# A new order of the eight steps of an attention head, with the maxima two heads ahead

## The chip, the cores and the metric

The kernel runs on the eight cores of one Trainium2 chip. Each core computes half of the tokens of one batch element on its own; the cores exchange nothing. The metric is device time in microseconds of the slowest core.

## The reference, cut to what matters

One transformer block with adaptive modulation: x has 4 batches of 1024 tokens with 512 channels, attention has 16 heads of 32 channels, the inner layer 2048.

```python
mod = silu(c) @ ada_w.T + ada_b                      # six vectors of 512 a batch
shift1, scale1, gate1, shift2, scale2, gate2 = split(mod, 6)
h = layernorm(x) * (1 + scale1) + shift1
q, k, v = split_heads(h @ qkv_w.T + qkv_b)           # 16 heads of 32
attn = where(mask, q @ k.T * 32 ** -0.5, -1e9)
x = x + gate1 * (softmax(attn) @ v @ proj_w.T + proj_b)
h = layernorm(x) * (1 + scale2) + shift2
x = x + gate2 * (gelu(h @ fc1_w.T + fc1_b) @ fc2_w.T + fc2_b)
```

## The kernel before, in words

Each core has 512 queries (QT = 4 tiles of 128) and 1024 keys (TT = 8 tiles). Products of float32 accuracy are made of float32r parts: a value is split into a high and a low half, and three products are summed. For the scores, the three products are stacked along the contraction: 96 rows of a stack (`q_st`, `k_st`) hold high and low halves of queries and keys for one head, a 97th the mask, and two more the negative maximum of each query's scores in two halves.

A head therefore goes through two score stages. `query_scores(i, qt)` makes the scores of one tile of queries against all keys (two products of 512 columns into the two banks of `s_tile[qt % 2]`), and VectorE takes the maximum of each row (`maximum`). When four maxima are there, `turn_maxima` turns them into rows on TensorE (into `s_tile[1]`), VectorE copies them out in two halves (`turn_out`, L808 and L810), and SyncE copies the rows into the stack (`load_max_rows`). Later, `key_scores(i, kt)` makes the scores again with keys on the partitions, now with the maximum subtracted; ScalarE takes the exponential (L638); `weigh` multiplies four tiles of exponentials with the values on four column strips of the array; GpSimd sums the exponentials for the denominators in three instructions a head (L476, L479, L482), after the fourth, sixth and eighth exponential.

Heads form four groups of four. The queries and keys of a group are made in "pieces" of twelve products (L1071). Group 0 and most of group 1 come before the heads; the other pieces fill the heads 0, 2, 3, 4, 6, 7 and 8 (`FILL`), in the steps of `FILL_SLOTS`. ScalarE and VectorE split a piece into halves and SyncE stacks them. The late weights of the pieces are split by ScalarE (high half) and by VectorE (`wqk_low`, L861). Heads 5, 9 and 13 also finish a group (`FINISH_AT`): sums of denominators with a matrix of ones (L1187), the joining of the column strips (L1199), then division (L889). SyncE spreads the denominators of groups 0 and 1 through memory and back as inverses. Heads 14 and 15 begin the output projection (L1209), with weights that VectorE multiplies by the gate (L946).

Every engine has its instructions in an order written by hand, and semaphores between them; nothing is reordered at run time. In head i TensorE does the key scores of head i and the query scores of head i + 2 (`LEAD`). The numbered steps below are the eight values of `kt` plus one. SyncE starts all transfers, in the order of its own program; a wait there holds all transfers behind it.

Of the kernel before, what the change touches and what calls it, by code (L numbers as in the profile page):

```python
# [48 lines left out]
FILL_SLOTS = {2: (0, 3), 4: (3, 4), 6: (7, 2), 7: (9, 3)}  # L49
# [4 lines left out]
GATES_AT = 4  # L54
MODS_AT = 3
QUERIES_AT = {g: i for i, (g, c) in FILL.items() if c == 0}
KEYS_AT = {g: i for i, (g, c) in FILL.items() if c == 2}
SCORE_SLOTS = {1: 1, 2: 2, 4: 3}
PROJECT_FROM = 14
# [24 lines left out]
def block_kernel(nc, x, cond_t, mask, ada, ada_b, wqk, qk_b, wv, v_b, wproj, proj_b, wfc1, fc1_b, wfc2, fc2_b, out):  # L84
# [4 lines left out]
    with ExitStack() as ctx:  # L89
# [102 lines left out]
        def piece_place(g, c):  # L192

            return fill_bank[:, :] if g else big_banks[(0, 1, 0)[c]]

# [59 lines left out]
        def _(sp):  # L255
# [101 lines left out]
            for i in range(HEADS):  # L357
# [4 lines left out]
                if i + 1 < HEADS:  # L362
                    load_max_rows(i + 1)
                if i == 0:

# [6 lines left out]
                if i == GATES_AT:  # L372
# [135 lines left out]
        def _(act):  # L508
# [118 lines left out]
            for i in range(HEADS):  # L627
                for kt in range(TT):
# [10 lines left out]
                    if kt == 2 and i - 1 in FILL and FILL[i - 1][1] == 0:  # L639
# [62 lines left out]
        def _(dve):  # L702
# [64 lines left out]
            def queries_full(g):  # L767
# [5 lines left out]
                nc.vector.scalar_tensor_tensor(out=q_full[:, :], in0=piece_place(g, 0), scalar=qk_bias[:, g, 0:1], in1=mask_q[:, :],  # L773
                                               op0=ALU.add, op1=ALU.mult).then_inc(q_full_ready, 1)

            def queries_split(g):
# [7 lines left out]
                nc.vector.tensor_tensor(q_lo[:, :], q_full[:, :], q_hi[:, :].bitcast(F32), ALU.subtract).then_inc(q_lo_ready, 1)  # L784
# [61 lines left out]
            for i in range(LEAD):  # L846
# [7 lines left out]
                else:  # L854
                    keys_low(1, 1)
# [13 lines left out]
            def invert_late(g):  # L869
# [5 lines left out]
                else:  # L875
                    dve.wait_ge(den_copied, g + 1)
                nc.vector.transpose(turned_sums, st_bank[0][:, :] if g == G - 1 else den_inv[:, g % 2, :]).then_inc(blocks_turned, 1)
# [26 lines left out]
            for i in range(HEADS):  # L904
                ahead = i + LEAD
                filled = FILL.get(i - 1)
                if i == GATES_AT:

                    dve.wait_ge(gates_turned, 1)
                    dve.wait_ge(turned, i + 2)  # L910
                    nc.vector.tensor_copy(gate_rows[:, :], s_tile[1][0:2 * KT, P:2 * P]).then_inc(gate_rows_ready, 1)
                if i + 1 < HEADS:
                    turn_out(i + 1)
# [27 lines left out]
                if i == PROJECT_FROM:  # L941
# [3 lines left out]
                    for g in range(G):  # L945
                        nc.vector.tensor_tensor(w_proj[:, g, :], w_proj[:, g, :], gates[:, 0, :], ALU.mult).then_inc(wproj_gated, 1)  # L946
                    invert_late(G - 2)
# [91 lines left out]
        def _(pe):  # L1039
# [52 lines left out]
            def query_scores(i, qt):  # L1092
# [85 lines left out]
            def denominators(g):  # L1178

                pe.wait_ge(parts_summed, HG * (g + 1))  # L1180
                if g <= 1:
                    pe.wait_ge(q_full_ready, g + 3)
                else:
                    pe.wait_ge(joined_copied, g)
                for part in range(2):
                    for h in range(HG):
# [227 lines left out]
```

## Time and profile before

| what | us |
|---|---|
| median of 3 runs (329.07 to 330.11) | 330.11 |
| the profiled execution, its own time | 333.54 |
| span of its slowest core (core 3; cores 324.6 to 331.8) | 331.8 |
| TensorE busy | 298.1 (90%) |
| VectorE busy | 208.3 (63%) |
| GpSimd busy | 199.1 (60%) |
| ScalarE busy | 156.6 (47%) |

The busy times are of the whole span. The heads run from about 76 to 222 us of it; before them lie the modulation, the first norm and the first pieces, after them the projection, the second norm and the inner layer. In the profile PE is TensorE's product, PEld its load of weights, DVE is VectorE, ACT ScalarE, POOL GpSimd, SPq the transfers that SyncE starts.

### The profile page before, as it was taken

How to read it: one execution, taken by the hardware profiler on the slowest of the kernel's cores; microseconds unless marked ns; L12 is line 12 of the kernel's file. 1: busy time of each engine (PE TensorE's matmuls, PEld its weight loads, DVE VectorE, ACT ScalarE, POOL GpSimd, SP SyncE). 2: the span in 40 equal slices, each digit the busy share in tenths (PEclk: the TensorE clock that was granted, in tenths of full speed). 3: DMA queues.
4: the chain of work that ended last, by engine and by line, in shares of the span. 5: the costliest groups of instructions: out<-in, count | busy, mean ns of one | idle time of the engine just before them, and what ended most of it. 6: DMA issues, size and time to landing. Idle time of an engine off the chain costs nothing.

```text
span 331.8 us, 3945 instructions; the slowest of 8 cores (324.6 to 331.8 us)
## 1 busy us (share of the span) xinstructions
PE 298.1 (90%) x1367; PEld 189.1 (57%) x1367; DVE 208.3 (63%) x285; ACT 156.6 (47%) x285; POOL 199.1 (60%) x119
## 2 busy tenths in 40 slices
PE   2088995998889999899999999999799999999995
PEld 2056783776445563564534433332388888888884
DVE  5698864597676767966667786905645971502524
ACT  1537803524746656565566768663537403204000
POOL 5344162920878776989969999999001994420600
PEclk9997999899999999999999999999999999999999
DMA  6997499510371174202624660015300303000002
GB/s 150 257 314 218 92 272 210 156 64 9 96 174 23 60 180 117 58 18 64 146 71 114 209 232 16 0 36 222 124 1 2 124 6 125 0 0 0 2 32 95
DMA packets 12774, 33.91 MB, mean 102 GB/s; under 512 B 3625, under 2 KB 4161, under 8 KB 11471
## 3 DMA queue, kind: packets, MB, share of 16 engines
q1 hardware_dynamic: 12754, 33.65, 35.9%
q8 instruction: 11, 0.18, 0.2%
q14 instruction: 9, 0.07, 0.1%
HBM read 22.98 MB, written 1.09 MB: 73 GB/s over the span
## 4 chain that ended last, share of the span: by engine, by line
PE 73%; DVE 8%; SPq 4%; DMA 4%; ACT 2%; issue 2%; DVEq 0%
PE s_tile L1335 13%; PE st_bank L1121 10%; PE pv_bank L1134 8%; PE s_tile L1106 8%; PE fill_bank L1071 7%; PE st_bank L1328 5%; DMA k_st<-k_lo 4%; PE s_tile L1209 4%; PE s_tile L1328 3%; SPq L292 3%; PE fill_bank L1328 2%; PE pv_bank L1328 2%; PE fill_bank L1089 2%; PE fill_bank L1187 2%; PE s_tile L1089 2%
## 5 line engine op out<-in xcount | busy, mean ns | idle before, releaser
L638 ACT ACTIVATE probs<-st_bank 128x512 f32<-128x512 f32 x128 | 72.1, 600 | 51.8 <-PE st_bank L1121 50.5
L802 DVE TENSOR_REDUCE neg_max<-s_tile 128x1 f32<-128x1024 f32 x64 | 75.6, 1209 | 6.8 <-PE s_tile L1106 6.8
L468 POOL TENSOR_TENSOR w_lo<-raw,w_hi 128x512 fp32r<-128x512 f32 x32 | 42.8, 1369 | 49.2 <-DVE w_hi L902 49.2
L1121 PE MATMUL st_bank<-q_st,k_st 99*128 99x512 f32 x128 | 53.8, 463 | 0.3 <-ACT probs L638 0.3
L476 POOL TENSOR_TENSOR sum_p<-probs 128x1024 f32<-128x1024 f32 x15 | 36.2, 2411 | 28.2 <-ACT probs L638 28.1
L1106 PE MATMUL s_tile<-k_st,q_st 97*128 97x512 f32 x128 | 42.1, 415 | 6.6 <-DMA k_st<-k_lo 3.0
L1121 PEld LDWEIGHTS st_bank<-q_st,k_st 99*128 99x128 f32 x128 | 23.7, 188 | 34.9 <-ACT probs L638 24.7
L482 POOL TENSOR_TENSOR sum_p<-sum_p,probs 128x1024 f32<-128x1024 f32 x15 | 36.7, 2448 | 1.2
L479 POOL TENSOR_TENSOR sum_p<-sum_p,probs 128x1024 f32<-128x1024 f32 x15 | 36.1, 2407 | 1.6 <-ACT probs L638 0.6
L1134 PE MATMUL pv_bank<-probs,v_tok 128*32 128x512 f32 x256 | 34.9, 603 | 0.5
L1106 PEld LDWEIGHTS s_tile<-k_st,q_st 97*128 97x128 f32 x128 | 22.0, 189 | 15.0 <-DVE neg_max L802 4.0
L1335 PE MATMUL s_tile<-w_hi,u_lo 128*128 128x512 f32 x64 | 24.9, 389 | 0.0
L1335 PE MATMUL s_tile<-w_hi,u_hi 128*128 128x512 f32 x64 | 24.9, 389 | 0.0
L1335 PE MATMUL s_tile<-w_lo,u_hi 128*128 128x512 f32 x64 | 24.9, 389 | 0.0
L808 DVE CAST max_rows<-s_tile 4x128 fp32r<-4x128 f32 x16 | 4.4, 278 | 28.5 <-PE s_tile L1112 28.5
L902 DVE CAST w_hi<-raw 128x512 fp32r<-128x512 f32 x20 | 21.3, 1128 | 0.0
L444 POOL TENSOR_TENSOR ada_buf<-ada_buf,silu_bc 128x512 f32<-128x512 f32 x11 | 13.9, 1303 | 8.5 <-DMA ada_buf<-in_ada 8.5
L698 ACT ACTIVATE u_hi<-st_bank,fc_bias 128x512 fp32r<-128x512 f32 x6 | 4.1, 690 | 29.2 <-PE st_bank L1328 29.2
L1017 DVE TENSOR_TENSOR u_lo<-st_bank,u_hi 128x512 fp32r<-128x512 f32 x6 | 4.0, 687 | 19.5 <-ACT st_bank L699 19.5
L1209 PE MATMUL s_tile<-w_proj,attn 128*128 128x512 f32 x32 | 15.8, 601 | 0.4 <-DVE attn L957 0.4
L1071 PE MATMUL fill_bank<-h_hi,wqk_hi 128*128 128x512 f32 x36 | 14.9, 414 | 0.0
L1071 PE MATMUL fill_bank<-h_hi,wqk_lo 128*128 128x512 f32 x36 | 14.3, 398 | 0.0
(216 smaller groups left out, 567.9 us busy)
## 6 DMA issues: line engine op xcount, KB each, us to landing
raw<-in_wfc SPq DMA_DIRECT2D x8, 1024.0 KB, 5.1
ada_buf<-in_ada SPq DMA_DIRECT2D x8, 512.0 KB, 11.1
k_st<-k_hi SPq DMA_DIRECT2D x32, 128.0 KB, 2.9
wqk_raw<-in_wqk SPq DMA_DIRECT2D x4, 512.0 KB, 8.6
q_st<-q_hi SPq DMA_DIRECT2D x32, 64.0 KB, 2.0
k_st<-k_lo SPq DMA_DIRECT2D x16, 128.0 KB, 3.0
x_own<-in_x SPq DMA_DIRECT2D x2, 512.0 KB, 8.3
x_rest<-in_x SPq DMA_DIRECT2D x2, 512.0 KB, 14.9
```

The source lines that it names most:

```text
L468: nc.gpsimd.tensor_tensor(lo[:, cols], raw[:, cols], hi[:, cols].bitcast(F32), ALU.subtract).then_inc(mlp_lo_ready, 1)
L476: nc.gpsimd.tensor_tensor(even_odd, probs[:, i % 2, 0:2, :], probs[:, i % 2, 2:4, :], ALU.add).then_inc(first_added, 1)
L479: nc.gpsimd.tensor_tensor(even_odd, even_odd, probs[:, i % 2, 4:6, :], ALU.add).then_inc(second_added, 1)
L482: nc.gpsimd.tensor_tensor(even_odd, even_odd, probs[:, i % 2, 6:8, :], ALU.add).then_inc(parts_summed, 1)
L638: nc.scalar.activation(probs[:, i % 2, kt, :], st_bank[kt % 2][:, :], ACT.Exp).then_inc(exp_done, 1)
L802: nc.vector.tensor_reduce(neg_max[:, i, qt:qt + 1], s_tile[qt % 2][:, :], AX_X, ALU.max, negate=True).then_inc(max_ready, 1)
L1071: last = nc.tensor.matmul(piece_place(g, c), w, h, start=n == 0, stop=n == len(products) - 1)
L1106: last = nc.tensor.matmul(s_tile[qt % 2][:, half * N:(half + 1) * N], q_st[buf][0:MAX_ROW, h, qt * P:(qt + 1) * P], k_st[buf][0:MAX_ROW, h ...
L1121: nc.tensor.matmul(st_bank[kt % 2][:, :], k_st[buf][0:ROWS, h, kt * P:(kt + 1) * P], q_st[buf][0:ROWS, h, :], start=True, stop=True).then_ ...
L1134: last = nc.tensor.matmul(pv_bank[j * HD:(j + 1) * HD, :], v_tok[:, kt, i * HD:(i + 1) * HD], probs[:, i % 2, kt, :], start=quad == 0, sto ...
L1328: last = nc.tensor.matmul(bank, w[c % 2][:, j, k, :], h[:, k, :], start=k == 0 and n == 0, stop=k == KT - 1 and n == TERMS - 1)
L1335: last = nc.tensor.matmul(big_banks[t], u[:, c % 2, j, t * P:(t + 1) * P], w[c % 2][:, j, :], start=c == 0 and j == 0 and n == 0, stop=c = ...
```

## The change

It gives the eight steps of a head another content. Query scores: tile 0 ahead of the steps and tiles 1, 2, 3 in steps 1, 3 and 4 (before 2, 3 and 5). Weighings: of the last head's second half in step 2 (as before), of this head's first half in step 6 (before 7). A piece: four products in each of steps 5, 7 and 8 (before three, four, two, three in steps 3, 5, 7, 8). The sums of denominators come in two parts in steps 4 and 5 (before one block in step 3).

The maxima of head i + 2 are turned at the end of step 8 of head i instead of at the start of head i + 1, which is the same place of TensorE's order except for the end of the first stage, where VectorE now copies head 1's turned maxima ahead of `keys_low(1, 1)`. On VectorE `turn_out(i + 2)` follows the four maxima in head i, and the splits of late weights, the inversion, the division, the gates and the modulation follow `turn_out`; before, they stood between the first and the second maximum. On SyncE `load_max_rows(i + 2)` stands at the end of head i's transfers; before, `load_max_rows(i + 1)` stood at their beginning. Late queries stay in their bank instead of going to `q_full`.

```diff
-FILL_SLOTS = {2: (0, 3), 4: (3, 4), 6: (7, 2), 7: (9, 3)}
+FILL_SLOTS = {4: (0, 4), 6: (4, 4), 7: (8, 4)}
...
-GATES_AT = 4
-MODS_AT = 3
+GATES_AT = 3
+MODS_AT = 2
-SCORE_SLOTS = {1: 1, 2: 2, 4: 3}
-PROJECT_FROM = 14
+SCORE_SLOTS = {0: 1, 2: 2, 3: 3}
+REST_AT, HALF_AT, TURN_AT = 1, 5, 7
+ONES_AT = {3: 0, 4: 1}
+JOIN_AT = 6
+PROJECT_FROM = 13
-RESIDUAL_SLOTS = {(HEADS - 1, 3): 0, (HEADS - 1, 5): 1}
+RESIDUAL_SLOTS = {(HEADS - 1, 3): 0, (HEADS - 1, 6): 1}
-PROJECT_SLOTS = [(HEADS - 2, kt) for kt in range(3, TT)] + [(HEADS - 1, kt) for kt in (0, 2, 4, 7)]
+PROJECT_SLOTS = [(HEADS - 2, kt) for kt in (2, 3, 4, 6, 7)] + [(HEADS - 1, kt) for kt in (0, 2, 4, 7)]
+        def full_queries(g):
+            return q_full[:, :] if g < 2 else piece_place(g, 0)
```

On SyncE:

```diff
-                if i + 1 < HEADS:
-                    load_max_rows(i + 1)
                 if i == 0:
+                    load_max_rows(1)
...
-                if i == GATES_AT:
+                if i == GATES_AT + 1:
...
+                if i + LEAD < HEADS:
+                    load_max_rows(i + LEAD)
```

On ScalarE:

```diff
-                        nc.scalar.activation(q_hi[:, :], q_full[:, :], ACT.Copy).then_inc(q_late_hi_ready, 1)
-                    if kt == 4 and i >= 1:
+                        nc.scalar.activation(q_hi[:, :], full_queries(g), ACT.Copy).then_inc(q_late_hi_ready, 1)
+                    if kt == 3 and i >= 1:
                         copy_partial(i - 1)
-                    if kt == 4 and i in FINISH_AT:
+                    if kt == 5 and i in FINISH_AT:
                         copy_denominators(FINISH_AT[i])
```

On VectorE:

```diff
-                nc.vector.tensor_tensor(q_lo[:, :], q_full[:, :], q_hi[:, :].bitcast(F32), ALU.subtract).then_inc(q_lo_ready, 1)
+                nc.vector.tensor_tensor(q_lo[:, :], full_queries(g), q_hi[:, :].bitcast(F32), ALU.subtract).then_inc(q_lo_ready, 1)
...
                 else:
+                    turn_out(1)
                     keys_low(1, 1)
...
-                if i + 1 < HEADS:
-                    turn_out(i + 1)
                 if ahead < HEADS:
                     maximum(ahead, 0)
...
                 elif filled:
                     queries_full(filled[0])
+                if ahead < HEADS:
+                    for qt in range(1, QT):
+                        maximum(ahead, qt)
+                        if qt == 1 and filled and filled[1] == 0:
+                            queries_split(filled[0])
+                    turn_out(ahead)
                 for n in range(2):
                     if i - n in WEIGHTS_AT:
                         wqk_low(WEIGHTS_AT[i - n], n)
...
-                if ahead < HEADS:
-                    for qt in range(1, QT):
-                        maximum(ahead, qt)
-                        if qt == 1 and filled and filled[1] == 0:
-                            queries_split(filled[0])
+                if i == GATES_AT:
+
+                    dve.wait_ge(gates_turned, 1)
+                    nc.vector.tensor_copy(gate_rows[:, :], s_tile[1][0:2 * KT, P:2 * P]).then_inc(gate_rows_ready, 1)
```

On TensorE, in `query_scores`:

```diff
+                if qt == 1 and i == GATES_AT + LEAD + 1:
+                    pe.wait_ge(gate_rows_ready, 1)
```

On TensorE, before the first part of `denominators`, and in the loop over heads and steps:

```diff
-                    pe.wait_ge(q_full_ready, g + 3)
+                        pe.wait_ge(q_lo_ready, g + 3)
...
                     if kt in SCORE_SLOTS and ahead < HEADS:
                         query_scores(ahead, SCORE_SLOTS[kt])
-                    if kt == 1 and i >= 1:
+                    if kt == REST_AT and i >= 1:
                         weigh(i - 1, 1)
-                    if kt == 6:
+                    if kt == HALF_AT:
                         weigh(i, 0)
...
+                    if i in FINISH_AT:
+                        if kt in ONES_AT:
+                            denominators(FINISH_AT[i], ONES_AT[kt])
+                        if kt == JOIN_AT:
+                            join_partials(FINISH_AT[i])
+                    if kt == TURN_AT and ahead < HEADS:
+                        if i == GATES_AT:
+                            pe.wait_ge(max_ready, QT * (ahead + 1))
+                            pe.wait_ge(gates_ready, 1)
+                            nc.tensor.transpose(s_tile[1][0:2 * KT, P:2 * P], mod[:, 4 * KT:6 * KT], ident[:, :]).then_inc(gates_turned, 1)
+                        turn_maxima(ahead)
```

## Rows read from the trace of the kernel before

**Rows 1.** The page's chain that ended last: shares of the span by engine.

```profile
PE 73%; DVE 8%; SPq 4%; DMA 4%; ACT 2%; issue 2%; DVEq 0%
```

**Rows 2.** Six heads: length; busy (count) of PE, PEld, DVE, ACT, POOL; clock, DMA.

```profile
104.25:113.33 9.08, 9.08 (x46) 5.36 (x45) 7.17 (x9) 5.62 (x11) 7.16 (x4) 1.00 0.17 58
113.33:122.80 9.47, 9.35 (x48) 5.45 (x47) 6.03 (x8) 5.64 (x11) 7.16 (x4) 1.00 0.46 117
122.80:132.67 9.87, 9.79 (x58) 3.79 (x57) 7.73 (x9) 6.39 (x13) 6.60 (x4) 1.00 0.57 137
132.67:143.02 10.35, 9.43 (x47) 5.33 (x46) 7.67 (x7) 5.81 (x11) 9.90 (x5) 1.00 0.19 47
...
152.10:161.89 9.79, 9.33 (x46) 5.29 (x45) 7.12 (x8) 5.63 (x11) 9.39 (x5) 1.00 0.57 133
...
171.76:178.80 7.04, 6.95 (x35) 3.12 (x33) 5.23 (x6) 5.22 (x10) 6.96 (x4) 1.00 0.28 69
```

**Rows 3.** Timeline of TensorE's products: start, length, line, count.

```profile
95.25 0.73 PE L1106 MATMUL s_tile<-k_st,q_st 97*128 97x512 f32 x2 [1.31 <-DMA k_st<-k_lo]
...
99.34 0.63 PE L1121 MATMUL st_bank<-q_st,k_st 99*128 99x512 f32 x2
...
104.25 0.27 PE L1112 MATMUL s_tile<-ident,neg_max 128*4 128x128 f32 x1
...
104.82 0.63 PE L1121 MATMUL st_bank<-q_st,k_st 99*128 99x512 f32 x2
105.29 0.70 PE L1106 MATMUL s_tile<-k_st,q_st 97*128 97x512 f32 x2
105.92 1.06 PE L1134 MATMUL pv_bank<-probs,v_tok 128*32 128x512 f32 x8
...
109.36 0.40 PE L1071 MATMUL fill_bank<-h_hi,wqk_lo 128*128 128x512 f32 x1
...
110.28 0.63 PE L1121 MATMUL st_bank<-q_st,k_st 99*128 99x512 f32 x2
```

**Rows 4.** Timeline of VectorE, around four places.

```profile
77.32 0.75 DVE L792 SCALAR_TENSOR_TENSOR k_lo<-fill_bank,qk_bias,k_hi 128x512 fp32r<-128x512 f32 x1 [1.63 <-ACT k_hi L559]
...
104.86 0.28 DVE L810 TENSOR_TENSOR max_rows<-s_tile,max_rows 4x128 f32<-4x128 f32 x1
105.07 1.20 DVE L802 TENSOR_REDUCE neg_max<-s_tile 128x1 f32<-128x1024 f32 x1
...
134.63 2.65 DVE L861 TENSOR_TENSOR wqk_lo<-wqk_raw,wqk_hi 128x512 fp32r<-128x512 f32 x1
...
154.72 1.45 DVE L889 TENSOR_TENSOR attn<-attn,den_inv 128x512 f32<-128x512 f32 x1
```

**Rows 5.** Timeline of GpSimd, in heads 2, 5, 6 and 8.

```profile
100.44 2.38 POOL L476 TENSOR_TENSOR sum_p<-probs 128x1024 f32<-128x1024 f32 x1 [2.66 <-ACT probs L638]
...
131.89 2.38 POOL L479 TENSOR_TENSOR sum_p<-sum_p,probs 128x1024 f32<-128x1024 f32 x1
134.35 2.39 POOL L482 TENSOR_TENSOR sum_p<-sum_p,probs 128x1024 f32<-128x1024 f32 x1
136.69 1.72 POOL L486 TENSOR_TENSOR proj_bias<-proj_bias,gates 128x512 f32<-128x512 f32 x1
...
155.58 1.72 POOL L490 TENSOR_TENSOR x_own<-x_own,proj_bias 128x512 f32<-128x512 f32 x1
```

**Rows 6.** Timeline of the transfers that SyncE starts.

```profile
78.60 1.19 SPq L320 DMA_DIRECT2D q_st<-max_rows  x2
...
179.02 0.43 SPq L355 DMA_DIRECT2D raw<-in_wfc  x1
...
181.02 0.42 SPq L400 DMA_DIRECT2D inv_dram<-den_cols  x1
...
184.59 1.71 SPq L403 DMA_DIRECT2D den_inv<-inv_dram  x4
```

**Rows 7.** Timeline of ScalarE in head 5.

```profile
126.50 0.62 ACT L645 ACTIVATE q_hi<-q_full 128x512 fp32r<-128x512 f32 x1
```

More of the change, by code:

```diff
@@ L772, in queries_full @@
                         dve.wait_ge(stack_loaded[h], 6 * 16 * g)
-                nc.vector.scalar_tensor_tensor(out=q_full[:, :], in0=piece_place(g, 0), scalar=qk_bias[:, g, 0:1], in1=mask_q[:, :],
+                nc.vector.scalar_tensor_tensor(out=full_queries(g), in0=piece_place(g, 0), scalar=qk_bias[:, g, 0:1], in1=mask_q[:, :],
                                                op0=ALU.add, op1=ALU.mult).then_inc(q_full_ready, 1)
@@ L876, in invert_late @@
                     dve.wait_ge(den_copied, g + 1)
+                    dve.wait_ge(attn_ready, G - 2)
                 nc.vector.transpose(turned_sums, st_bank[0][:, :] if g == G - 1 else den_inv[:, g % 2, :]).then_inc(blocks_turned, 1)
@@ L906, in _ @@
                 filled = FILL.get(i - 1)
[L907 to L911, printed above, removed]
-                if i + 1 < HEADS:
-                    turn_out(i + 1)
                 if ahead < HEADS:
@@ L946, in _ @@
                         nc.vector.tensor_tensor(w_proj[:, g, :], w_proj[:, g, :], gates[:, 0, :], ALU.mult).then_inc(wproj_gated, 1)
+                if i == PROJECT_FROM + 1:
                     invert_late(G - 2)
@@ L1176, in join_tail_sum, with denominators @@
                                  start=True, stop=True).then_inc(den_full, 1)
-            def denominators(g):
-                pe.wait_ge(parts_summed, HG * (g + 1))
-                if g <= 1:
-                    pe.wait_ge(q_full_ready, g + 3)
[L1183 to L1186, printed above, removed]
-                        last = nc.tensor.matmul(fill_bank[h * HD:(h + 1) * HD, :], ones[:, :], sum_p[:, (HG * g + h) % PARTIALS, part, :],
-                                                start=part == 0, stop=part == 1)
-                last.then_inc(den_full, 1)
+            def denominators(g, part):
+                if part == 0:
+                    pe.wait_ge(parts_summed, HG * (g + 1))
+                    if g <= 1:
+                        pe.wait_ge(q_lo_ready, g + 3)
+                    else:
+                        pe.wait_ge(joined_copied, g)
+                for h in range(HG):
+                    last = nc.tensor.matmul(fill_bank[h * HD:(h + 1) * HD, :], ones[:, :], sum_p[:, (HG * g + h) % PARTIALS, part, :],
+                                            start=part == 0, stop=part == 1)
+                if part == 1:
+                    last.then_inc(den_full, 1)
             def join_partials(g):
@@ L1248, in _ @@
                     piece(1, 1)
+                    turn_maxima(1)
             def fill(i, kt):
@@ L1265, in _ @@
                 ahead = i + LEAD
-                if i + 1 < HEADS:
-                    pe.wait_ge(max_ready, QT * (i + 2))
-                    if i == GATES_AT:
-                        pe.wait_ge(gates_ready, 1)
-                        nc.tensor.transpose(s_tile[1][0:2 * KT, P:2 * P], mod[:, 4 * KT:6 * KT], ident[:, :]).then_inc(gates_turned, 1)
-                    turn_maxima(i + 1)
                 if ahead < HEADS:
@@ L1285, in _ @@
                         fill(i, kt)
-                    if kt == 2 and i in FINISH_AT:
-                        denominators(FINISH_AT[i])
-                    if kt == 6 and i in FINISH_AT:
-                        join_partials(FINISH_AT[i])
+                    if i in FINISH_AT:
[9 more added lines that the diff above has]
+                        turn_maxima(ahead)
                     if (i, kt) in PROJECT_SLOTS:
```

## The prediction

> **What bounds the kernel now.** I read three views in this order. The chain of waits says that TensorE carries 73% of the path to the end [rows 1]. The table of stretches, cut at each turning of maxima, gives the length of every head: 9.08 us for a head that also computes a piece (head 3; head 7 has the same, heads 4, 6 and 8 take 9.47, 10.35 and 9.79), 9.87 for one that finishes a group (head 5; head 9 the same, head 13 9.92), 7.04 for each of the bare heads 10 to 12 [rows 2]. In head 3 TensorE is busy 9.08 of 9.08, so a plan that only reorders wins nothing there; what it can win is the 0.92 and 0.46 that TensorE idles in heads 6 and 8 and the stalls that bare heads hide in their products. The timelines then give the steps. Let T be the start of the turning of maxima that opens a head. In head 3 T is 104.25 and the second score pair, Q1, starts at T+1.04 [rows 3]. Q1 is not free to start earlier: VectorE's second copy of the turned maxima ends at T+0.89 [rows 4], and Q1 follows that by 0.15.
>
> **A head in the new plan, walked through.** Prices from head 3 [rows 3]: the first pair Q0 is through and K0 starts at T+0.57; two key products take 0.47, so K is 0.235; a score pair costs the same 0.47; a weighing holds the array for about 1.0 (its eight products show 1.06), and I allow 0.1 on entering and 0.1 on leaving it; four piece products take 0.92. Q1 now stands ahead of K1, so it is due at T+0.80 and waits until T+1.04: 0.2 that the old place behind K1 hid. From there: K1 1.51, first weighing 1.84, K2 2.84, Q2 3.17, K3 3.64, Q3 3.9, K4 4.4, four piece products to 5.6, K5, second weighing 5.9, K6, four, K7 8.2, four, next T at 9.3. A bare head runs to 6.9. Moving Q3 and the weighings forward gains nothing where TensorE was full, and maxima that come out earlier still wait for a turning that stands last.
>
> **What decides: VectorE's order.** The old order did the split of the late weights and the division between the first and second maximum of a head; the new one does them after the copy of the turned maxima, which is at T+0.9 of the next head, in front of that head's first maximum. Their price: the split that began at 134.63 took 2.65 us. GpSimd's sum in progress ran from 134.35 to 136.74, and the split ended at 137.28, 0.54 later; GpSimd's next instruction took 1.72. The division of 154.72 ended at 156.17, just 0.6 after GpSimd began its next instruction at 155.58 [rows 4, 5]. So an instruction whose operands all lie in SBUF ends about 0.55 after GpSimd's current one. The maxima, which read a bank, take 1.20 [rows 4]. The Trainium skill says why ("SBUF — State Buffer", section "SBUF: two separate sides"): the two engines share a pair of ports under an exclusive lock, held for a whole instruction; these rows agree. By its condition the low half of the late queries, which the change lets read a bank, would never wait for GpSimd, and heads 5 and 9 would keep the price of item 5; as a locked instruction it could add one sum, 2.4, to each.
>
> Where is GpSimd at T+0.9? The first sum of a head begins 1.1 after K3 starts (99.34 and 100.44 in head 2 [rows 3, 5]), so at T+4.75; it takes 2.38 and the next can start 2.46 after it (131.89 and 134.35). The third runs from about T'+0.2 to T'+2.65, T' being the next head's T. After heads 5, 9 and 13, whose last key product stands behind the joining, it waits for the last exponential and runs T'+0.75 to T'+3.15. The late instruction asks at T'+0.9, is granted at 2.65 and ends at 3.2; the first maximum ends at 4.35; Q2, due at 3.17, waits until 4.45 (+1.3), and Q3 waits for the second maximum, +0.35, or +1.0 where a key split stands between the two. In the old plan the second maximum was due only at T+4.6.
>
> **The sum**, against the heads of [rows 2]:
> 1. Start. Head 1's turned maxima were copied behind a key split that waited 1.63 for ScalarE [rows 4]; now they go ahead of it, at 76.7 by head 3's 0.3 after the turning. SyncE's unbroken chain of issues, which begins with their rows at 78.60 and ends with the stack of keys whose landing held the scores at 95.25 [rows 3, 6], starts 1.28 earlier: −1.3. Heads 0 and 1 hide under it. Bounds −1.6 and 0.
> 2. Head 2: the first late split, mostly in the shade of that wait: +0.5.
> 3. Heads 3, 4, 6, 7, 8 at 9.3 instead of 47.77 together: −1.3; the gates' turning, now in head 3, and their copy, which Q1 of head 4 awaits: +0.3.
> 4. Late instructions ahead of heads 3 (split and modulation, 2.3), 6 (split; the third sum ends at 3.15, so 1.7 and 0.35: 2.05) and 7 (split, 2.0), the small reciprocal ahead of head 8 (0.2): +6.5.
> 5. Heads 5 and 9. The sums of denominators now await the low half of the queries instead of the full ones. The high half ended at 127.12 in the old head 5, T+4.32 [rows 7]; K2 comes 0.2 later in the new plan, the low half takes 0.7: T+5.3, where the step is due at 4.6. A head of 10.5 instead of 9.87: +1.2 for both. In head 9 the division stands ahead of the first maximum too: +1.7.
> 6. Heads 10 to 12 at 6.9: −0.4.
> 7. Head 13, SyncE. Its maxima's rows stood ahead of the spread of inverted denominators and now stand behind it. The columns are inverted at T+1.1 of head 12; the store releases SyncE 1.5 later at the least, four loads are issued in 1.7, then the projection's 1 MB at T+4.3, then the rows by T+6, due at T+7.5. The small store issued at 181.02, 2.0 after a 1 MB load, let SyncE go on only at 184.59, 5.6 after that load [rows 6]. In the same way the rows land at T+9.9: 2.5 late, of which head 13 wins back 0.4: +2.1. Bounds 0 (they land as soon as issued) and 3.5 (the store is slow as well).
> 8. Head 14: the division, then the gated projection weights, from T+0.9; the third sum holds both until T+3.15. First weights at T+4.4; the first projection, a step earlier than before, is due at T+2.6: +1.8.
> The total is +11.2, of which the lock (items 2, 5's 1.7, 8 and 6.3 of 4) is 10.3, between 0 and 13. Moved at no cost: copies of partial sums and denominators (ScalarE is busy 5.6 of 9.08 us [rows 2]; without that cover 0.5 a head), the residual a step later, the gates' store, the denominators in two parts (0.2, in items 5 and 7). Queries written in place in their bank are the same instruction.
>
> The profiled execution took 333.54 (span 331.8), the median of the runs is 330.11; +11.2 gives 344.7 there, so **341** as a median.
>
> **Rivals.**
> A. In half the places a boundary between two sums falls near T+0.9, as ScalarE and the residuals shift them: half of the lock, total +6, 336. Against: a head longer than three sums (7.4) lets GpSimd start at the exponential each time, so the phase repeats.
> B. The other side: GpSimd's third sum starts after VectorE's request, and VectorE goes first. It decides if the late instruction ends before T+1.95, for then the first maximum is out before Q2 is due; the lock's 10.3 go and +0.9 is left: 331, no slower; 329 where item 7 is at its lower bound too. For: after heads 5, 9 and 13 the sum starts at T+0.75, close to the request. Against: in the other places it starts 0.7 before it.
> C. Head 13's rows land in time though a megabyte stands before them: total +8.7, 338.8. The Trainium skill ("DMA: Bandwidth & Descriptors", section "Queues, rings and completion order") says that completion is not first in, first out for one issuer, by which they could; but each ring is taken in order. The store of 181.02 speaks for the wait.
> D. It gets worse: a second lock (modulation behind the split, weights behind the division), 2.4 each time: two of them give 346.
>
> **How the numbers follow.** The sum, 337 to 345, with C inside it: 0.62 (C 0.2 of that). A, 333 to 337: 0.16. B: 0.12, of which faster 0.07, same 0.05. D: 0.10. The range is 331 to 345.5; it leaves out D and half of B. About 0.3% (1 us) is what this kernel's runs can tell from no change: faster 0.07, same 0.05, slower 0.88.
>
> **What would show it.** Right: heads 3, 7 and 9 of 11 to 12 us; Q2 and Q3 waiting for maxima, 1 to 1.7 and 0.35 to 1.0; splits and divisions that begin just after a copy of turned maxima and last 1.5 to 2.5; the denominators' first products waiting 0.7 for the low queries; K0 of head 13 held by a DMA; the first projection waiting for weights. Wrong: late instructions of 0.6 to 0.7 us, or heads 3 and 7 of 9.3 or less. The prediction falls if the third sum starts after T+0.9, or if VectorE's instruction gets in ahead of it.

## The result, and the profile after

The changed kernel takes 353.77 us (median of 4 runs, 352.94 to 355.06) where the kernel before takes 330.11: a ratio of 1.067 with a 95% interval of 1.063 to 1.072. The forecast was 341 with a range of 331 to 345.5. The sign was right, the size was half of what came, and the range missed it.

The profiled execution took 353.11, the span of its slowest core (core 4) 351.3. On the chips that ran the experiments some cores stood at a granted clock of 0.81 through most of the heads, with every kernel, the one before too; experiments are therefore compared by the spans of the cores with a mean granted clock above 0.953 (the undisturbed ones), given as their median and number. For the kernel before this is 326.3 us (226 spans, 323.1 to 332.4; 326.0 to 326.4 on each of the three chips), for the changed one, run before the experiments and not beside them, 347.1 (32 spans, 340.6 to 353.3). The expectations give times of the slowest core, which lie above such medians: 330.11 against 326.3 before, 353.77 against 347.1 after the change.

The chain of waits answers to [rows 1]:

```profile
PE 71%; DVE 11%; DMA 7%; issue 4%; SPq 3%; ACT 2%; DVEq 0%
```

The waits for VectorE and for transfers have grown, TensorE is still the path. The table of stretches answers to [rows 2]: heads 0, 3, 5, 6, 7, 9, 13 and 14 of core 4 (length, busy time and count of PE, PEld, DVE, ACT, POOL, granted clock, DMA share, GB/s; head 14 up to the weighing in the second step of head 15):

```profile
69.87:80.83 10.96, 10.11 (x38) 6.04 (x37) 5.85 (x7) 5.36 (x9) 4.76 (x2) 0.84 0.25 56
98.85:112.12 13.27, 11.35 (x47) 6.42 (x46) 8.15 (x10) 5.96 (x10) 7.23 (x4) 0.87 0.12 40
121.69:132.70 11.01, 10.15 (x59) 3.54 (x58) 6.43 (x8) 6.46 (x12) 5.56 (x4) 1.00 0.60 145
132.70:142.94 10.24, 9.76 (x46) 5.29 (x45) 6.64 (x7) 6.25 (x11) 10.08 (x5) 1.00 0.11 25
142.94:156.38 13.44, 11.26 (x47) 6.34 (x46) 8.44 (x8) 5.95 (x10) 9.30 (x5) 0.87 0.00 1
165.83:179.93 14.10, 12.18 (x58) 3.68 (x57) 8.70 (x9) 5.65 (x10) 7.15 (x5) 0.88 0.58 135
200.77:217.96 17.19, 14.85 (x59) 5.05 (x57) 5.37 (x6) 7.76 (x14) 9.18 (x5) 0.70 0.46 171
217.96:233.06 15.10, 12.23 (x40) 5.04 (x38) 9.87 (x11) 8.78 (x16) 10.61 (x5) 0.89 0.00 0
```

The clock column is what to see. It read 1.00 in every row of [rows 2]; here it is below 1.00 in six of these eight heads, and in them TensorE is also busier for about the same work: 11.35 us in head 3, against 9.87 on a core whose clock stayed at 1.00 (core 3, below) and 9.08 before. The timeline of TensorE in head 3 shows where it happens:

```profile
101.76 0.49 PE L1131 MATMUL st_bank<-q_st,k_st 99*128 99x512 f32 x1
103.28 0.74 PE L1116 MATMUL s_tile<-k_st,q_st 97*128 97x512 f32 x2 [1.03 <-DVE neg_max L809]
103.86 0.40 PE L1131 MATMUL st_bank<-q_st,k_st 99*128 99x512 f32 x1
105.07 1.22 PE L1116 MATMUL s_tile<-k_st,q_st 97*128 97x512 f32 x2 [0.82 <-DVE neg_max L809]
106.09 0.63 PE L1131 MATMUL st_bank<-q_st,k_st 99*128 99x512 f32 x1
106.52 0.63 PE L1079 MATMUL fill_bank<-h_hi,wqk_lo 128*128 128x512 f32 x1
106.95 0.63 PE L1079 MATMUL fill_bank<-h_hi,wqk_hi 128*128 128x512 f32 x1
...
109.92 0.40 PE L1079 MATMUL fill_bank<-h_hi,wqk_hi 128*128 128x512 f32 x1
110.17 0.40 PE L1079 MATMUL fill_bank<-h_lo,wqk_hi 128*128 128x512 f32 x1
```

The forecast's waits are there: 1.03 us for the first maximum, 0.82 for the second. Behind them the products of a piece start 0.43 us apart and are shown as 0.63 long; three microseconds later they are 0.25 apart and 0.40 long again. That is TensorE at 1.2 GHz and back at 2.4, a fall of the clock for short. This part was not in the sum.

The late instructions of VectorE, and beside them GpSimd (answers to [rows 4, 5]):

```profile
98.87 2.39 POOL L489 TENSOR_TENSOR sum_p<-sum_p,probs 128x1024 f32<-128x1024 f32 x1
99.68 2.13 DVE L869 TENSOR_TENSOR wqk_lo<-wqk_raw,wqk_hi 128x512 fp32r<-128x512 f32 x1
...
132.22 2.38 POOL L486 TENSOR_TENSOR sum_p<-sum_p,probs 128x1024 f32<-128x1024 f32 x1
133.53 1.63 DVE L869 TENSOR_TENSOR wqk_lo<-wqk_raw,wqk_hi 128x512 fp32r<-128x512 f32 x1
...
219.93 2.68 POOL L489 TENSOR_TENSOR sum_p<-sum_p,probs 128x1024 f32<-128x1024 f32 x1
220.32 4.64 DVE L953 TENSOR_TENSOR w_proj<-w_proj,gates 128x512 f32<-128x512 f32 x4
```

The split of 99.68 ends at 101.81, 0.55 after GpSimd's third sum, as foreseen. The one of 133.53 ends 0.56 after the second sum: in head 5 GpSimd had started a sum later, since the two-part denominators free its buffers later.

Head 13, on TensorE and on SyncE's queue (answers to [rows 6]):

```profile
194.92 0.33 SPq L405 DMA_DIRECT2D inv_dram<-den_cols  x1
196.32 1.72 SPq L408 DMA_DIRECT2D den_inv<-inv_dram  x4
198.08 0.42 SPq L414 DMA_DIRECT2D w_proj<-in_wproj  x1
198.55 1.20 SPq L326 DMA_DIRECT2D q_st<-max_rows  x2
...
203.84 0.79 PE L1131 MATMUL st_bank<-q_st,k_st 99*128 99x512 f32 x1 [2.34 <-DMA q_st<-max_rows]
```

The rows are issued behind the projection's megabyte and land about 5.3 us later. TensorE waits 2.34 us and goes on at the lower clock: the same product takes 0.79 here and 0.49 at 101.76.

The same waits do not bring the fall on every core. Heads 3, 9 and 13 of core 3 of the same execution, where the maxima were as late and the rows of head 13 were waited for 1.67 us:

```profile
97.37:109.15 11.78, 9.87 (x47) 5.36 (x46) 8.04 (x10) 5.96 (x10) 7.26 (x4) 1.00 0.14 46
162.90:175.42 12.52, 10.62 (x59) 3.52 (x58) 8.68 (x9) 5.65 (x10) 7.15 (x5) 1.00 0.54 127
196.27:208.52 12.25, 10.29 (x58) 3.59 (x57) 5.18 (x6) 7.77 (x14) 9.20 (x5) 1.00 0.59 224
```

A fall costs 1.49 us in head 3 (13.27 against 11.78) and 1.58 in head 9 (14.10 against 12.52); on core 1 head 9 takes 16.85 at 0.70, 4.33 more. Head 13 of core 4 takes 4.94 more than that of core 3, of which 0.67 is the longer wait. Of the eight cores, one shows a fall in head 0, five in head 3, all in head 7, two in head 9, three in head 13. In head 3 the waits are alike on all eight (0.99 to 1.03, then 0.81 or 0.82). In head 13 the three cores that fell had waited 2.34 to 2.71 us and the other five 1.66 to 1.98; the length alone does not decide, as in experiment 10 a wait of 1.71 brought a fall there too (core 3, 13.78 us at 0.88).

### The profile page after: what moved, and what is told of

It reads as the page before. It is cut to its first block, busy times and chain, and to the rows that moved or that the text cites. A ratio compares the mean times of both kernels' runs of the same rounds, so it can differ in the third digit from the quotient of the medians.

```text
span 351.3 us, 3931 instructions; the slowest of 8 cores (340.6 to 351.3 us)
## 1 busy us (share of the span) xinstructions
PE 314.0 (89%) x1367; PEld 193.0 (55%) x1367; DVE 203.4 (58%) x285; ACT 160.3 (46%) x285; POOL 199.3 (57%) x119
## 3 DMA queue, kind: packets, MB, share of 16 engines
HBM read 22.98 MB, written 1.09 MB: 68 GB/s over the span
## 4 chain that ended last, share of the span: by engine, by line
PE 71%; DVE 11%; DMA 7%; issue 4%; SPq 3%; ACT 2%; DVEq 0%
PE s_tile L1348 12%; PE st_bank L1131 9%; PE fill_bank L1079 7%; PE pv_bank L1144 7%; PE s_tile L1116 6%; PE st_bank L1341 5%; DMA wqk_raw<-in_wqk 4%; PE s_tile L1220 4%; DVE neg_max L809 4%; PE s_tile L1341 3%; PE fill_bank L1197 2%; PE pv_bank L1097 2%; PE fill_bank L1097 2%; PE pv_bank L1341 2%; PE fill_bank L1341 2%
## 5 line engine op out<-in xcount | busy, mean ns | idle before, releaser
L645 ACT ACTIVATE probs<-st_bank 128x512 f32<-128x512 f32 x128 | 75.6, 599 | 72.0 <-PE st_bank L1131 70.5
L1131 PE MATMUL st_bank<-q_st,k_st 99*128 99x512 f32 x128 | 62.3, 495 | 2.7 <-DMA q_st<-max_rows 2.3
L1116 PE MATMUL s_tile<-k_st,q_st 97*128 97x512 f32 x128 | 45.8, 446 | 9.1 <-DVE neg_max L809 8.2
L1131 PEld LDWEIGHTS st_bank<-q_st,k_st 99*128 99x128 f32 x128 | 25.5, 202 | 49.3 <-ACT probs L645 30.5
L1144 PE MATMUL pv_bank<-probs,v_tok 128*32 128x512 f32 x256 | 35.9, 620 | 0.3
L1116 PEld LDWEIGHTS s_tile<-k_st,q_st 97*128 97x128 f32 x128 | 21.9, 199 | 23.0 <-DVE neg_max L809 13.7
L451 POOL TENSOR_TENSOR ada_buf<-ada_buf,silu_bc 128x512 f32<-128x512 f32 x11 | 15.2, 1410 | 12.5 <-DMA ada_buf<-in_ada 12.5
L1220 PE MATMUL s_tile<-w_proj,attn 128*128 128x512 f32 x32 | 17.3, 649 | 2.9 <-issue 2.5
L1079 PE MATMUL fill_bank<-h_hi,wqk_lo 128*128 128x512 f32 x36 | 15.7, 437 | 0.0
```

What stands on the lines that cost most here:

```text
L645: nc.scalar.activation(probs[:, i % 2, kt, :], st_bank[kt % 2][:, :], ACT.Exp).then_inc(exp_done, 1)
L1079: last = nc.tensor.matmul(piece_place(g, c), w, h, start=n == 0, stop=n == len(products) - 1)
L1116: last = nc.tensor.matmul(s_tile[qt % 2][:, half * N:(half + 1) * N], q_st[buf][0:MAX_ROW, h, qt * P:(qt + 1) * P], k_st[buf][0:MAX_ROW, h ...
L1131: nc.tensor.matmul(st_bank[kt % 2][:, :], k_st[buf][0:ROWS, h, kt * P:(kt + 1) * P], q_st[buf][0:ROWS, h, :], start=True, stop=True).then_ ...
L1144: last = nc.tensor.matmul(pv_bank[j * HD:(j + 1) * HD, :], v_tok[:, kt, i * HD:(i + 1) * HD], probs[:, i % 2, kt, :], start=quad == 0, sto ...
```

## The experiments

Theory A: each wait of TensorE for late data costs its own length, and its clock may fall behind it, for 1.5 us or more. Rival B: the waits cost only their length, and the clock falls for another reason.

**1. VectorE's order undone, all but the modulation and the last division.**

```diff
+                for n in range(2):
+                    if i - n in WEIGHTS_AT:
+                        wqk_low(WEIGHTS_AT[i - n], n)
+                for g in SPREAD_AT:
...
+                        invert_columns(g)
...
+                        divide(g)
                 if ahead < HEADS:
                     for qt in range(1, QT):
...
                     turn_out(ahead)
-                for n in range(2):
...
-                        divide(g)
```

> The kernel after with one part undone: VectorE's late instructions (weight splits, inversion, division, gates, modulation) stand again between a head's first and second maximum, not ahead of the first. Everything else is as after. Theory A (the waits of the second, third and fourth query scores for a late maximum each make TensorE's granted clock fall behind them, so a wait costs its own length and again as much or more in products at the lower clock): heads 3, 7, 9 and 14 lose 13.27, 13.44, 14.10 and 15.10 us for about 9.8 to 11.5, the granted clock in them comes back to 1.00, and the time is about 342 us against 353.8 of the kernel after. Rival B (the waits cost only their own length, as the sum on record has it, and the clock falls for another reason): the waits of 1.0 and 0.8 us go, the low clock stays somewhere in these heads, and the time is about 346 to 347.

The modulation was in fact left late, and so were the gates' copy and the gated weights. Measured: 334.8 us (14 spans), 12.3 below the changed kernel. Heads 7 and 9 of core 4 went to 9.48 and 11.00 at clock 1.00, head 3 stayed. What was left late, and what the early scores make of work put back:

```profile
99.82 2.05 DVE L945 TENSOR_TENSOR mod<-mod,mod_bias 128x16 f32<-128x16 f32 x1
...
103.25 0.73 PE L1116 MATMUL s_tile<-k_st,q_st 97*128 97x512 f32 x2 [0.87 <-DVE neg_max L809]
...
195.74 2.71 DVE L898 TENSOR_TENSOR attn<-attn,den_inv 128x512 f32<-128x512 f32 x1
...
199.63 0.73 PE L1116 MATMUL s_tile<-k_st,q_st 97*128 97x512 f32 x2 [1.60 <-DVE neg_max L809]
```

An addition of 128 by 16 elements took 2.05 us in place of the split, at the same spot, and head 3 kept its two waits and its fall (13.21 at 0.87). The wait in head 13 for the rows was gone too, although SyncE's order was that of the change.

**2. SyncE's order undone.**

```diff
+                if i + 1 < HEADS:
+                    load_max_rows(i + 1)
...
-                if i + LEAD < HEADS:
-                    load_max_rows(i + LEAD)
```

> The kernel after with another part undone: SyncE copies the rows of the next head's maxima at the beginning of a head's transfers again, ahead of the spread of inverted denominators and of the projection's megabyte. Everything else is as after. Theory A: the wait of 2.3 us ahead of the first key scores of head 13 goes, and with it the low clock of its next 10 us; head 13 goes from 17.19 to about 10 us, and the time is about 347 against 353.8. Rival B (only the wait goes): head 13 about 14.8, the time about 351.5.

Measured: 348.8 us (14 spans), no gain, and the wait is still there: 3.23 us on core 2.

```profile
197.22 0.42 SPq L415 DMA_DIRECT2D w_proj<-in_wproj  x1
197.69 1.20 SPq L326 DMA_DIRECT2D q_st<-max_rows  x2
...
203.86 0.49 PE L1130 MATMUL st_bank<-q_st,k_st 99*128 99x512 f32 x1 [3.23 <-DMA q_st<-max_rows]
```

Neither theory had this. The end of one head's transfers and the beginning of the next head's are the same place in SyncE's order, so for head 13 the edit moves nothing. In the kernel before, these rows stood behind the megabyte as well, but went out 6.1 us ahead of head 13 (192.88), where the changed kernel has 2.2 (198.55 and 200.77):

```profile
186.34 0.42 SPq L409 DMA_DIRECT2D w_proj<-in_wproj  x1
186.81 1.20 SPq L320 DMA_DIRECT2D q_st<-max_rows  x2
```

What moved is the inversion on VectorE, now behind the turned maxima of the next head, for which SyncE's spread waits. That belongs to VectorE's order.

**3. Both undone.**

> Both parts undone at once: VectorE's order and SyncE's order are those of before; TensorE's new plan of steps, the pieces of four products and ScalarE's copies are as after. Theory A: 335 us, with the granted clock at 1.00 in all heads. Rival B: about 341 to 344, with low clock left in some heads. If it is 330 or less the new plan of steps alone is worth a gain.

Measured: 335.3 us (22 spans), as the first. Nothing came from SyncE's part. Theory A's 1.00 in all heads did not come: head 3, with the modulation still late, fell on three of the four cores that were not at 0.81 (12.74 to 13.23 us at 0.87).

**4. TensorE kept at work in the waits, with float32 products.**

```diff
+                    nc.tensor.matmul(bank, ident[:, :], v_bias[:, :], start=True, stop=True)
...
+                    if (i, kt) == (13, 0):
...
+                        spin(fill_bank[:, :], 9)
                     key_scores(i, kt)
+                    if i in (3, 7, 9) and kt in (2, 3):
...
+                        spin(st_bank[(kt + 1) % 2][:, :], 4 if kt == 2 else 3)
...
                             pe.wait_ge(rows_ready, HEADS)
...
+                            spin(fill_bank[:, :], 10)
```

> The kernel after with nothing undone, but with TensorE kept at work in its waits: products of the identity with a row of biases, whose results nobody reads, stand ahead of the third and fourth query scores of heads 3, 7 and 9 (four and three products of 512 columns), ahead of the first key scores of head 13 (nine) and of the first projection (ten). VectorE's and SyncE's orders and so the late maxima are as after. Theory A (TensorE's idling in the waits makes its clock fall): the waited-for data come as late as before, but the granted clock stays at 1.00 behind them; heads 3, 7 and 9 of about 11.5 instead of 13.3 to 14.1, head 13 of about 12.4 instead of 17.2, the time about 342 to 344. Rival B (the clock falls for another reason than idle time, say for the load of all cores): no gain, 353 to 356, since there is more work and the same waits.

Measured: 361.9 us (22 spans). The float32 products last longer than the waits they were to fill, so the time says nothing: head 3 took 15.44. The clock does: it is 1.00 in the heads 0 to 13 of all eight cores. Head 3 of core 3:

```profile
99.41:114.85 15.44, 15.37 (x61) 8.11 (x60) 8.23 (x10) 5.96 (x10) 7.22 (x4) 1.00 0.11 35
```

**5. The same with short products** (copies of a key score product; the same places and counts).

```diff
+                    nc.tensor.matmul(bank, k_st[i // HG % 2][0:ROWS, i % HG, kt * P:(kt + 1) * P], q_st[i // HG % 2][0:ROWS, i % HG, :], start=True, stop=True)
```

> The kernel after with TensorE kept at work in its waits, now with short products: copies of a key score product whose results nobody reads, four and three ahead of the third and fourth query scores of heads 3, 7 and 9, nine ahead of the first key scores of head 13, ten ahead of the first projection; the expected length of each is 0.23 us where the float32 products of the earlier trial took about 0.9. Theory A: granted clock 1.00 in these heads on every undisturbed core; heads 3, 7, 9 of 11.8, 12.0 and 12.5, head 13 of about 12.5, spans of undisturbed cores about 340 to 342, where the kernel after has 341 to 351. Rival B: falls and spans as in the kernel after.

Measured: 340.4 us (26 spans, 336.2 to 343.5), 6.7 below the changed kernel though it does more work. Heads 3, 7 and 13 of core 1, and the place in head 3 (L1277 are the added products):

```profile
95.82:107.63 11.81, 11.50 (x54) 6.61 (x53) 8.04 (x10) 5.96 (x10) 7.25 (x4) 1.00 0.14 46
138.43:150.37 11.94, 11.42 (x54) 6.52 (x52) 8.32 (x8) 5.96 (x10) 9.33 (x5) 1.00 0.01 2
193.16:205.41 12.25, 12.08 (x67) 5.28 (x66) 5.18 (x6) 7.77 (x14) 9.30 (x5) 1.00 0.62 224
```

```profile
99.06 1.09 PE L1277 MATMUL st_bank<-q_st,k_st 99*128 99x512 f32 x4
100.24 0.73 PE L1116 MATMUL s_tile<-k_st,q_st 97*128 97x512 f32 x2
...
102.83 0.40 PE L1079 MATMUL fill_bank<-h_hi,wqk_lo 128*128 128x512 f32 x1
```

The score pairs start where the maxima let them, at T+4.42 and T+6.21, as in the changed kernel (T+4.43 and T+6.22): the waits are as long, only filled. The piece behind them runs at 0.40 a product. In head 7, where the clock fell on all eight cores, it falls on neither of the two undisturbed cores of this execution; the six others, which stood at 0.81, stay at 0.81, where five of the six such cores of experiment 2 went to 0.73. Head 0, where no product was added, still fell on one of the two (10.97 us at 0.84). On core 5, whose clock had come back to 1.00 just ahead, head 13 fell all the same (15.36 at 0.89): its nine products had ended 1.17 us before the rows came. Two other cores with 0.74 and 0.82 left open there did not fall. A holds for heads 3, 7 and 9: the waits are there, and with TensorE at work in them the clock stays. The Trainium skill ("TensorE: Matmul & The Clock Gate", section "A second HAM failure mode: psum-queue depth-cycling") says that an engine that idles for moments between groups of products can swing between its two rates and lose throughput; the rows of heads 3 and 7 agree.

**6. The modulation put back as well** (on the first).

```diff
-MODS_AT = 2
+MODS_AT = 3
...
+                if i == MODS_AT:
...
+                    done = step(nc.vector.tensor_tensor(mod[:, 2 * KT:], mod[:, 2 * KT:], mod_bias[:, 2 * KT:], ALU.add))
...
                 if ahead < HEADS:
                     for qt in range(1, QT):
```

> The kernel after with all of VectorE's late work where it stood before (splits, inversion, division and now the modulation too, between the first and second maximum); TensorE's plan of steps is the new one. Theory A (each wait of TensorE for a late maximum costs its length, and where the granted clock falls behind it about 1.5 us more): head 3 of 13.2 us (11.6 where the clock stays) becomes 9.7 on every core, heads 0 to 14 together about 141 us, the span of an undisturbed core about 331 to 333, against 335 for the first experiment and 341 to 351 for the kernel after. Rival B (the clock falls by chance of the core, whatever waits there are): head 3 still falls to 0.87 on some cores.

Measured: 332.6 us (26 spans), and 336.6 as a time. Head 3 is 9.74 us at 1.00 on all eight cores; rival B wanted falls there. But head 2 fell on six of the eight (13.7 at 0.88) and was 12.2 on the others: the split now stands between its first and second maximum, and the fourth score pair, moved a step forward, waits 2.04 us for it.

**7. The query scores back in steps 2, 3 and 5 as well.**

```diff
-SCORE_SLOTS = {0: 1, 2: 2, 3: 3}
+SCORE_SLOTS = {1: 1, 2: 2, 4: 3}
```

> The kernel before this one, and the query scores back in steps 2, 3 and 5 as well. What is left of the change: weighings in step 6, pieces four products at a time, the denominators in two parts behind the low queries, low queries read from the bank, the turning placed last. Theory A: the waits of the third and fourth query scores go; head 13 goes from 12.1 to about 10, heads 5 and 9 stay at 10.5 to 11 for the low queries; heads 0 to 14 together about 139, span about 328 to 330, within 1% of the kernel before. Rival C (the rest of the plan has a price of its own, in the denominators or the pieces): no gain against the kernel before this one, 331 or more.

Measured: 329.6 us (38 spans), 333.8 as a time, 1.2% above the kernel before beside it (329.7 and 329.9). Head 13 went to 10.70. Heads 5 and 9 took 11.25, more than foreseen, with the denominators waiting:

```profile
122.07 1.07 PE L1197 MATMUL fill_bank<-sum_p,ones 128*32 128x512 f32 x8 [1.28 <-DVE q_lo L791]
```

**8. The query scores alone put back, VectorE's work late.**

```diff
-SCORE_SLOTS = {0: 1, 2: 2, 3: 3}
+SCORE_SLOTS = {1: 1, 2: 2, 4: 3}
```

(on the changed kernel itself)

> The kernel after with one part undone: query scores in steps 2, 3 and 5 again instead of 1, 3 and 4. VectorE's late work stays ahead of the first maximum. Theory A1 (early scores and late work make the waits together; either alone is nearly free): heads 3 and 7 about 10 us, span about 332. Theory A2 (the late work alone holds the third score pair, which is in step 3 in both orders, until the first maximum at about T+4.4): heads 3 and 7 still 11 to 12, of which the fourth pair's wait of 0.8 is gone; span about 337 to 342. The holding of head 13's rows stays in both, since the inversion is still late.

Measured: 342.9 us (34 spans), 4.2 below the changed kernel; head 3 of 11.7 to 14.3, with waits of 1.51 and 0.58 on a core without a fall. A2 it is for heads 3 and 9: a late instruction holds the first maximum whatever the step of the later pairs, though the fourth pair keeps 0.58 of a wait that A2 had gone. Head 7 at 9.7 us is A1's: its split cost nothing there.

**9. The late queries copied out of their bank again** (on the seventh).

```diff
-            return q_full[:, :] if g < 2 else piece_place(g, 0)
+            return q_full[:, :]
...
-                        pe.wait_ge(q_lo_ready, g + 3)
+                        pe.wait_ge(q_full_ready, g + 3)
```

> The kernel with VectorE's late work and the query scores back in their old places, and now the late queries copied out of the bank as before, so that the sums of denominators wait for that copy and not for the low half. Theory A (the wait for the low half is the whole price of heads 5 and 9): these go from 11.24 to about 9.9 to 10.1 us each, the other heads stay, the span is about 2.4 us shorter than 328.8 to 332 and the time about 331 to 331.5. Rival: the denominators in two parts, two steps later, have their price, and heads 5 and 9 stay above 10.7.

Measured: 326.5 us (34 spans), level with 326.3 of the kernel before. Theory A holds, head 5 is full again:

```profile
117.16:127.05 9.89, 9.89 (x59) 3.52 (x58) 6.97 (x9) 6.50 (x12) 5.36 (x4) 1.00 0.63 148
```

**10. The lock by itself: a short third sum** (on the changed kernel; it leaves out all but 16 of each 512 columns of GpSimd's third sum).

```diff
-                nc.gpsimd.tensor_tensor(even_odd, even_odd, probs[:, i % 2, 6:8, :], ALU.add)
+                nc.gpsimd.tensor_tensor(even_odd[:, :, 0:16], even_odd[:, :, 0:16], probs[:, i % 2, 6:8, 0:16], ALU.add)
```

> The kernel after with GpSimd's third sum of exponentials of each head cut to 16 of its 512 columns, so that part of the computation of the denominators is left out; GpSimd is then idle where VectorE's late instructions ask. Theory of the lock: the late splits and divisions take about 0.65 instead of 1.6 to 2.7 us, the third score pair of heads 3, 7 and 9 waits little or not at all (0 to 0.3), heads 3 and 7 about 9.7 to 10.5. If a late instruction itself is slow or the lock is not GpSimd's, they keep 1.6 to 2.7 us. Both theories of the clock agree that heads without waits show 1.00.

Measured: 335.9 us (6 spans, of one execution), 11.2 below. Core 6, head 3 (head 7 takes 10.50), and the split ahead of head 3's maxima:

```profile
96.03:106.36 10.33, 9.62 (x47) 5.37 (x46) 6.58 (x10) 5.96 (x10) 5.12 (x4) 1.00 0.14 53
```

```profile
96.05 0.25 POOL L489 TENSOR_TENSOR sum_p<-sum_p,probs 128x32 f32<-128x32 f32 x1
96.85 0.67 DVE L869 TENSOR_TENSOR wqk_lo<-wqk_raw,wqk_hi 128x512 fp32r<-128x512 f32 x1
...
100.78 0.73 PE L1116 MATMUL s_tile<-k_st,q_st 97*128 97x512 f32 x2 [0.63 <-DVE neg_max L809]
```

With GpSimd idle the split takes 0.67 where it took 2.13, one wait of 0.63 is left of two, and heads 3, 7 and 9 stay at 1.00 on all six undisturbed cores. Not all of the lateness was GpSimd's third sum: the split of head 7 still took 1.23, the division of head 9 1.55. Both met GpSimd's next instruction and ended 0.55 after it, the split here:

```profile
137.42 1.28 POOL L497 TENSOR_TENSOR x_own<-x_own,proj_bias 128x512 f32<-128x512 f32 x1
138.02 1.23 DVE L869 TENSOR_TENSOR wqk_lo<-wqk_raw,wqk_hi 128x512 fp32r<-128x512 f32 x1
```

Head 13, whose wait for the rows this leaves, still fell on five of the six.

**11 and 12. Two attempts at a gain.**

> The kernel before with two things of the change alone: the turned maxima of head 1 copied ahead of the key split, and in heads 2 and 6 alone, whose late weights are split in the same head, the pieces in steps 5, 7 and 8, four products at a time. Heads 3, 4, 7 and 8 keep their old steps. Head 6 should go from 10.35 to about 9.4 us as it did in the runs with the new plan, heads 0 to 2 from 27.9 together to about 27; the time about 328 to 329, 0.3 to 0.6% faster than before. If head 2's piece matters to the transfer that the next heads wait for, or the saved time is taken up by another wait, 330.

> The best head of each plan put together: the kernel with the late queries copied out, VectorE's late work and the query scores in their old places, but the splits of the third group's weights (heads 1 and 2) behind the turned maxima, where head 2 was 10.8 us instead of 11.9, and the pieces of heads 3, 4, 7 and 8 in their old steps, where these heads were 0.2 to 0.35 us shorter. Weighings in step 6 and the pieces of heads 0, 2 and 6 in four products stay as in the change. If these lengths add up, heads 0 to 14 are 2 us shorter than in the kernel with the queries copied out and 1.5 shorter than before: 328 to 329 against 330. If the lengths hang together (the old piece steps need the old weighing in step 7), no gain: 330 to 331.

Neither won. The first: ratio 1.005, interval 1.001 to 1.009. Heads 0 to 2 stayed at 27.9 us together. Head 6 went up to 11.0 us, 12.5 with a fall, not down to 9.4: the three products that stood in step 3 had covered part of the wait of the fourth score pair, which now stands bare behind the split.

```profile
128.79 2.65 DVE L864 TENSOR_TENSOR wqk_lo<-wqk_raw,wqk_hi 128x512 fp32r<-128x512 f32 x1
...
132.63 0.72 PE L1109 MATMUL s_tile<-k_st,q_st 97*128 97x512 f32 x2 [1.36 <-DVE neg_max L804]
```

The second: 327.1 (38 spans). Head 2 came to 10.83 as hoped on two cores, but fell on two others (12.71 and 12.84), and head 3 went from 9.51 to 11.13: the second half of the split, late again, held its first maximum.

## Why the prediction was wrong

The mechanism of the lock was right, and experiments 6 and 10 show it: VectorE's late work asks for its operands under a sum of GpSimd, ends 0.55 after it, and holds the first maximum, so the third and fourth score pairs wait. Foreseen were 1.3 and 0.35 to 1.0; head 3 shows 1.03 and 0.82, head 7 1.28 and 0.83.

**The step that failed is the sum, and in it the pricing of a wait.** Items 4, 5, 7 and 8 entered each wait with its own length and TensorE's clock at 1.00 throughout. Filled with products the waits cost what they last; open, they brought falls, on two of the eight cores in head 9 and on all eight in head 7. By head, in us (head 14 up to the weighing in the second step of head 15; the filled run is core 1 of experiment 5, the last column core 4 of the changed kernel):

| item | head | forecast | filled waits | changed kernel |
|---|---|---|---|---|
| 1 | 0 and 1 | 16.0 | 16.45 | 17.91 |
| 2 | 2 | 11.1 | 11.09 | 11.07 |
| 4 | 3 | 11.6 | 11.81 | 13.27 |
| 3 | 4 | 9.6 | 9.54 | 9.57 |
| 5 | 5 | 10.5 | 10.98 | 11.01 |
| 4 | 6 | 11.35 | 10.28 | 10.24 |
| 4 | 7 | 11.3 | 11.94 | 13.44 |
| 4 | 8 | 9.5 | 9.47 | 9.45 |
| 5 | 9 | 12.2 | 12.50 | 14.10 |
| 6 | 10 to 12 | 20.7 | 20.82 | 20.84 |
| 7 | 13 | 12.0 | 12.25 | 17.19 |
| 8 | 14 | 12.5 | 13.49 | 15.10 |

The filled column adds up to 150.6, 2.2 above the forecast's 148.4; the last one to 163.2, 12.6 more. That the filled column comes so near is in part luck: head 6 lies 1.07 below its forecast, heads 7 and 14 lie 0.64 and 0.99 above. From the first turning to the end of the span the kernel before takes 265.8 us (core 3), the filled run 279.4 (core 1), the changed kernel 291.8 (core 4) and 282.7 on its best core. By the medians filling gives back 6.7 of the 20.8 (347.1 to 340.4); the 14.1 that stay stand against a forecast of 11.2. The metric is the slowest of eight cores, and falls come core by core, so it collects them.

The price could have been read ahead of time, in a core whose rows the forecast did not use. Heads 1 and 2 of core 1 of the kernel before:

```profile
81.59:89.33 7.74, 6.84 (x35) 3.10 (x33) 7.13 (x8) 6.20 (x12) 6.52 (x4) 1.00 0.39 95
89.33:101.44 12.11, 10.81 (x47) 5.98 (x46) 6.46 (x7) 5.44 (x10) 7.76 (x4) 0.86 0.51 116
```

Head 2 there waits 1.30 us for the stack of keys, and takes 12.11 at 0.86; on core 3, with a wait of 1.31 [rows 3], it takes 10.59 at 1.00. A difference of 1.5, as in head 3 of the changed kernel.

**Item 7 had the path nearly as it ran, and a wrong reason for it.** On core 4 head 12 begins at 193.83: the store went out at T+1.09, SyncE went on 1.40 later, the megabyte went out at T+4.25, and the rows were there at T+10.0, where the forecast has 1.1, 1.5, 4.3 and 9.9. But it takes the rows to have stood ahead of the spread before. SyncE's order is not changed for head 13; the inversion on VectorE is what came later, and with it back (experiment 1) the wait is gone. Filled, head 13 takes 12.25 against the 12.0 of the forecast; open, up to 17.19.

**Smaller terms.** Head 6's 2.05 was 0.9, since the sum in progress was the second one, ending at T+1.9. Head 14's 1.8 was 2.8: the gated weights met GpSimd's next sum behind the division (219.93 and 220.32 above), which is rival D's double lock in one place. Item 5's wait for the low queries is 0.79 in the changed kernel and 1.28 with the scores in their old steps; taken away alone it gave back 1.36 in head 5. The low half itself took 0.69 and 0.68 us in heads 5 and 9, both times with GpSimd idle, so whether it would have waited for a sum was not put to the test. Item 1 gave 0.8 of its 1.3. Heads 4, 8 and 10 to 12 came out within 0.15. These are sizes of terms that the sum has; the clock was not a term at all.

**The rivals.** A (half of the locks) and B (none) did not happen, C neither: the rows did wait behind the megabyte. Experiments 6, 7 and 9 take the change apart, in medians of undisturbed cores: late work back 347.1 to 332.6, scores back to 329.6, queries out to 326.5. So VectorE's order is 14.5 of the 20.8, the early scores 3.0, the queries left in their bank 3.1, the rest of the plan 0.2. Each step was measured with the ones before it undone, and experiment 8 shows that order matters: the scores alone give 4.2.

## What to carry to other kernels

A wait on an engine that is otherwise full can cost more than its length: look for a place in any core's trace where its granted clock fell behind a wait, and price the new waits at both rates before narrowing a range. When an order is changed on several engines, follow the last instruction that each queue really waits for; the same place in a loop can be the end of one turn or the start of the next. An instruction whose data come late has to stand where nothing is due behind it, and moving the work that hid it bares the wait.

## What the runs showed of the hardware that was not expected

Waits of 1.03 and 0.82 us, with 1.0 us of products between them, were followed by half the clock on five of eight cores and not on the other three, with the same program and the same waits. In head 7, with 1.25 to 1.30 and 0.82 or 0.83, all eight fell. An addition of 128 by 16 elements, 0.16 us in the changed kernel behind the split, took 2.05 when it was the one to ask while GpSimd was at work. It ended at 101.87, 0.03 after GpSimd's sum (99.45, 2.39 long), where the splits of 128 by 512, 0.67 long with GpSimd idle, end 0.55 after one. So the 0.55 of the forecast is not a fixed delay: most of it is the instruction's own length.
